# A graph layer's add of gathered rows: from VectorE to one accumulating DMA per chunk

**Profile.** How to read it: one execution, slowest core, us unless ns; L and a number is a source line. 1 busy time by engine, 2 the same in 40 slices (tenths; PEclk the granted TensorE clock), 3 DMA queues, 4 the chain that set the end, 5 groups by cost and what they waited for, 6 DMA issues and landing times.

```text
span 1275.5 us, 20498 instructions
## 1 busy us (share of the span) xinstructions
PE 992.4 (78%) x6178; PEld 766.6 (60%) x6178; DVE 1087.0 (85%) x1432; ACT 628.0 (49%) x1349; POOL 923.1 (72%) x851
## 2 busy tenths in 40 slices
PE   0006789887888888888889888888888888888884
PEld 0005576666666665766666666667666757666662
DVE  7937798898999899989988898999898989998982
ACT  4412455454545455554545454546455454545553
POOL 5467777777777777777777777777777777777700
PEclk9999898898999899989998899999898899998996
DMA  9342545353544444454444454444445454444410
GB/s 254 153 145 51 134 126 143 107 147 103 154 129 121 132 122 134 122 140 123 139 118 132 110 142 133 119 133 119 133 121 138 114 151 119 135 133 119 115 31 7
DMA packets 173442, 159.53 MB, mean 125 GB/s; under 512 B 19811, under 2 KB 151411, under 8 KB 173411
## 3 DMA queue, kind: packets, MB, share of 16 engines
q1 hardware_dynamic: 146819, 104.66, 28.0%
q0 software_dynamic: 26592, 54.51, 16.9%
HBM read 148.81 MB, written 10.29 MB: 125 GB/s over the span
## 4 chain that ended last, share of the span: by engine, by line
POOL 66%; issue 21%; DVE 7%; ACT 2%; PE 2%; DMA 1%; DVEq 0%; POOLq 0%; SPq 0%; ACTq 0%
POOL S L491 66%; ACT MM L511 1%; DVE zM L751 1%; DVE MM L759 1%; DVE MM L680 1%; DVE S L780 1%; DVE xnm L674 1%; DVE MM L683 1%; DMA hn_rows<-MM 1%; DMA S<-hn_rows,gidx 0%; DMA S<-in_x 0%; DVE oT L802 0%; DVE xmv L671 0%; PE DN L959 0%; PE DN L961 0%
## 5 line engine op out<-in xcount | busy, mean ns | idle before, releaser
L491 POOL DMA_INDIRECT S<-hn_rows,gidx x831 | 890.6, 1072 | 269.5 <-issue 252.9
L959 PE MATMUL DN<-OH,ex 128*128 128x128 f32 x1662 | 330.7, 281 | 10.5 <-DVE S L780 10.3
L961 PE MATMUL DN<-OH,S 128*128 128x128 f32 x1662 | 325.6, 278 | 0.0
L959 PEld LDWEIGHTS DN<-OH,ex 128*128 128x128 f32 x1662 | 259.3, 197 | 17.9 <-DVE S L780 17.8
L961 PEld LDWEIGHTS DN<-OH,S 128*128 128x128 f32 x1662 | 257.2, 195 | 0.0
L751 DVE TENSOR_TENSOR_SCAN zM<-cap,MM,zM 128x1920 f32<-128x1920 bf16 (+1 forms) x56 | 234.0, 4178 | 12.1 <-PE zM L939 9.1
L952 PE MATMUL MT<-MM,negI 128*128 128x512 f32 (+1 forms) x444 | 234.6, 612 | 0.0
L759 DVE TENSOR_TENSOR_SCAN MM<-cap,zM 128x1920 f32<-128x1920 bf16 (+1 forms) x56 | 230.2, 4110 | 0.0
L565 ACT ACTIVATE ex<-MT 128x512 f32<-128x512 f32 x222 | 120.0, 566 | 146.1 <-PE MT L952 146.1
L950 PEld LDWEIGHTS MT<-ident,MM 128*128 128x128 f32 x831 | 107.4, 151 | 128.1 <-issue 104.9
L939 PE MATMUL zM<-ident,MM 128*128 128x128 f32 x831 | 131.0, 309 | 57.2 <-ACT MM L554 56.5
(11 more groups left out here) (106 smaller groups left out, 897.3 us busy)
## 6 DMA issues: line engine op xcount, KB each, us to landing
S<-in_edge_attr SPq DMA_DIRECT2D x55, 960.0 KB, 5.8
cap<-cap_row SPq DMA_DIRECT2D x56, 480.2 KB
S<-hn_rows,gidx POOLq DMA_INDIRECT x831
xw<-xh_rows SPq DMA_DIRECT2D x56, 64.0 KB, 1.9
hw<-hn_rows SPq DMA_DIRECT2D x56, 64.0 KB, 2.0
out_rows<-res SPq DMA_DIRECT2D x56, 64.0 KB
S<-in_x SPq DMA_DIRECT2D x4, 768.0 KB, 6.9
xh_rows<-S SPq DMA_DIRECT2D x4, 768.0 KB, 4.1
```

What stands on the lines that cost most here:

```text
L491: gp.indirect_dma_start(S[:, c.row, j, :], None, hn_dram[:, :], bass.IndirectOffsetOnAxis(ap=gidx[:, c.slot, j:j + 1], axis=0)).then_inc(s ...
L959: pe.matmul(DN[:, 0:P], ex[:, c.par, j, :], OH[:, c.par, j, :], start=(j == 0), stop=(j == c.tiles - 1), skip_group_check=True)
L961: ins = pe.matmul(DN[:, P:2 * P], S[:, c.msg, j, :], OH[:, c.par, j, :], start=False, stop=(j == c.tiles - 1), skip_group_check=True)
```

**Starting point.**

- runs, median: 1278.64 us
- profiled execution, its own time: 1277.33 us
- its span: 1275.5 us
- mean granted TensorE clock: 0.944 of full speed
- busy: VectorE / TensorE matmul / GpSimd / ScalarE: 85% / 78% / 72% / 49%
- chain that ended last: GpSimd 66%, issue 21%, VectorE 7%
- first and last gather start: 68.9 and 1211.5 us

**Computes.**

```python
h  = relu(layernorm(x));  x = x + h                  # outer residual (from h = max(_layernorm(x), 0))
hn = relu((h - bn_mean) * rsqrt(bn_var + 1e-5) * bn_weight + bn_bias)
msg = relu(hn[src] + edge_attr) + 1e-7               # gather, add, relu
logits = msg * t
ex = exp(logits - segment_max(logits, dst)[dst])
alpha = ex / (segment_sum(ex, dst)[dst] + 1e-16)
out = segment_sum(msg * alpha, dst) + hn
y = relu(layernorm(out @ W1 + b1) * ln_w + ln_b) @ W2 + b2
result = x + y
```

**Patch.** GpSimd no longer only gathers. Behind the fourth gather of chunk c (or at once, where there is no chunk c), it waits until the gathers and the edge rows of chunk c-1 have landed and issues one DMA from `c.row` to `c.msg` in SBUF that accumulates into the target. VectorE's add is gone. `s_add` now counts 16 per chunk, by the DMA.

```diff
+            BEHIND = 4
+
+            def add_rows(c):
+                gp.wait_ge(s_g[c.slot], 16 * (T * c.rounds(SLOTS) - (T - c.tiles)))
+                if c.last:
+                    gp.wait_ge(s_tail, 16 * 3)
+                else:
+                    gp.wait_ge(s_ea[c.slot], 16 * c.rounds(SLOTS))
+                wait_count(gp, s_add, 16 * c.k)
+                gp.sem_inc(s_turn_gp, 1)
+                n = c.tiles
+                gp.dma_start(S[:, c.msg, 0:n, :], S[:, c.row, 0:n, :], accum_op=ALU.add).then_inc(s_add, 16)
+
             def turn(c):
                 if not c.exists():
+                    if c.back(1).exists():
+                        add_rows(c.back(1))
                     return
...
-                    gp.wait_ge(s_add, c.k - RING + 1)
+                    gp.wait_ge(s_add, 16 * (c.k - RING + 1))
                 gp.sem_inc(s_turn_gp, 1)
                 for j in range(c.tiles):
+                    if j == BEHIND and c.back(1).exists():
+                        add_rows(c.back(1))
                     gp.indirect_dma_start(S[:, c.row, j, :], None, hn_dram[:, :],
...
-                act.wait_ge(s_add, c.k + 1)
+                act.wait_ge(s_add, 16 * (c.k + 1))
...
-            def add_rows(c):
-                v.wait_ge(s_g[c.slot], 16 * (T * c.rounds(SLOTS) - (T - c.tiles)))
...
-                v.tensor_tensor(S[:, c.msg, 0:n, :], S[:, c.msg, 0:n, :], S[:, c.row, 0:n, :], ALU.add).then_inc(s_add, 1)
-
...
-                if n.exists():
-                    add_rows(n)
...
-            add_rows(Chunk(0, 0))
             onehot(Chunk(0, 0))
             turns(v, turn)
```

**Predicted.** GpSimd was taken to bound the loop: some 80 us of collisions with VectorE's add go, 70 us of new DMAs come, 10 us less in sum. Predicted 1268 us, 8 times in 10 between 1230 and 1345.

**Outcome.** The edit saved 1.5% of the run time.

The changed kernel takes 1260.91 us (median of four runs, 1259.48 to 1263.76) against 1279.41 us before (median of four runs): a ratio of 0.985, 95% interval 0.9824 to 0.9877. It is faster by 1.5%. The profiled execution took 1259.48 us, its span is 1257.3 us.

A forecast was written before the change was run, and what follows sets the result against it.

The forecast's parts named there:

- The cause: GpSimd's gathers in the loop: the one meeting VectorE's add loses 1.3 to 1.6 us in each of 56 chunks, some 80 us.
- The price of the DMA: GpSimd's queue: one more DMA per chunk, estimated at one gather with its issue, 1.25 us, 70 us over 56 chunks.
- VectorE takes that up: Behind the DMA: the sum lands later than VectorE's add did, but VectorE, some 2 us a chunk freer, absorbs it.
- The other side: GpSimd before the add's DMA: waiting for late-landing gathers, it stands still 1.5 us a chunk more, giving 1352 us; slower 0.41.

**Why the prediction was right about the cause, and where its terms were off.**

**The cause.** The forecast: GpSimd sets the pace of the loop and loses 1.3 to 1.6 us in each chunk where a gather meets VectorE's add; the change takes that away and pays with one more DMA on GpSimd. This is what happened, and the meetings that went are the main cause of the gain. In the trace of before, 55 gathers ended behind an add and took 79.1 us beyond an undisturbed 0.944 us each, 1.44 us apiece. After the change the gathers' busy time had fallen by 81.1 us (890.6 to 809.5), where about 80 us was forecast. That the sum came out so near is partly luck: gathers that meet VectorE's weighting, also a product of two SBUF operands, lost 27.2 us before and 16.6 after, and the two gathers behind each new DMA cost 7.9 us, neither of which the forecast had.

Adding to the changed kernel a VectorE operation of the add's form brought 95.7 us, one of the same length that reads a single operand from SBUF only 12.9 us. So 82.8 us come with the form, the meeting of the two engines, and not with VectorE's load; for the 12.9 us that is open, as VectorE was nearly full in that run. The Trainium skill says of such meetings, in "SBUF — State Buffer", section "Who interferes with whom", that a VectorE instruction with two SBUF inputs contends with a GpSimd instruction that reads SBUF, and that one with at most one such input outside the two-port modes does not. The traces agree: a gather under the extra add took 1.73 us and ended after it, those under the one-hot 0.94 us.

**The price of the DMA was set too high.** The forecast took one gather with its issue, 1.25 us a chunk, 70 us. The DMA held GpSimd for 1.02 us, 55 of them 55.9 us inside the stretch of gathers; the 0.30 us of issue does not come on top. The two gathers behind it are 0.15 us longer together, the 7.9 us above, which are inside the 81.1 us. So the stretch of gathers fell by 25.5 us and not by 10.

**"VectorE takes that up" failed.** The forecast let VectorE, freed of 2 us a chunk, absorb the later landing of the sum, and put the tail behind the last gather at nothing. It became 7.3 us longer. The sum lands 8.3 us after its issue, and the issue stands 5.0 us behind the chunk's last gather. The changed kernel's chain that ended last has this path of one chunk, from the sum through the relu and the transposes to the scan:

```profile
1103.21 8.26 DMA S<-S
1111.50 1.80 ACT S L564
...
1115.26 3.37 PE zM L943 x15
1118.64 4.22 DVE zM L768
```

By the timelines the scan of the last full chunk starts 20.4 us behind its last gather (1178.3 to 1198.6), where it was 14.1 us before (1204.2 to 1218.3); 6.3 of the tail's 7.3 us are this. Here is that chunk in the changed kernel:

```profile
1183.28 1.02 POOL L492 DMA_DIRECT2D S<-S  x1
1191.44 1.80 ACT L564 ACTIVATE S<-S 128x1920 f32<-128x1920 f32 x1
...
1196.47 0.98 PE L943 MATMUL zM<-ident,MM 128*128 128x128 f32 x7 [0.19 <-ACT MM L571]
...
1198.63 4.22 DVE L768 TENSOR_TENSOR_SCAN zM<-cap,MM,zM 128x1920 f32<-128x1920 bf16 x1
```

The transposes ended at 1197.5 us, 19.2 us behind the last gather, so even an idle VectorE could have begun the scan only 1.2 us earlier: about 5 of the 6.3 us lie in the later sum, where no freed time of VectorE reaches. Nor did VectorE become freer. Most of the freed time came back as idle time in front of two of its instructions that follow a register load (each addresses a table by a node number that is first read from SBUF into a register): 42.3 to 88.5 us before the aggregation, 4.4 to 80.9 us before the merge, 122.7 us together against the 120.1 us of adds taken away. With another VectorE operation of 2.15 us put in the add's place (a second write of the one-hot) the merge's wait was 4.3 us again, so the add had covered it.

**The other side did not come.** The forecast priced at 1352 us a GpSimd that stands still for landed gathers behind the fourth gather, since one landing had taken 5.65 us. It never did: behind every chunk's last gather but the very last the DMA was issued 5.0 us later, the four gathers and nothing else. Landings on the changed kernel's chain took 2.4 to 2.5 us, less than those 5.0. The transfers did get slower (a 960 KB edge load lands in 11.0 us, before in 5.8), but their slack held; the only wait of the 56 was 8.0 us for the last chunk's edge rows.

Together: 81.1 us won, 55.9 us paid, 7.3 us lost in the tail make 17.9 us; the span fell by 18.2 us and the time by 18.5 us. 10 us were forecast, since the DMA was priced 14 us too high and the tail's 7 us were left out. The two errors offset each other in part, which is luck.

**What stays open.** That an earlier place for the DMA shortens the tail was not tried. Whether VectorE's load or the shifted turn cost the 12.9 us was not separated. Why the wait before the aggregation doubles was not isolated either (below).

**What to carry to other kernels.**

Where an engine runs without a pause, compare the mean of its repeated instruction with the undisturbed one, and look at what the other engine does when the long ones end: 0.13 us on each of 831 gathers was 107 us here, 79 of them at the add. Moving a VectorE operation of two SBUF operands away from GpSimd's gathers was worth that collision, not the operation's own length; moving it onto GpSimd's queue cost about 1 us each. Before counting on freed time of an engine, see what its old work covered: the wait in front of the merge came into sight when the add left. And a result that lands later lengthens the tail by its own path, which free time on a later engine does not shorten.

**What was not expected of the hardware.**

- An accumulating DMA of 128 x 7680 B from SBUF to SBUF held GpSimd for 1.02 us, hardly more than an indirect gather of 64 KB (0.94 us), and landed in 8.3 us; its bytes raised the DMA engines' share in the loop from 0.46 to 0.74.
- The wait of VectorE in front of the aggregation, behind a register load, was 0.75 us a chunk before (42.3 / 56), 0.73 with the add left out, and 1.36 to 1.58 us in the three kernels with the accumulating DMA. It goes with that traffic; how was not shown.
